# Moving work between GpSimd, ScalarE and VectorE in the first loop of a latent-attention kernel

### Which function is being tuned?

```python
# layer 1: attention over the context, no scale on the scores
x = x + softmax(layernorm(x) @ wq @ (c @ wk).T) @ (c @ wv)
# layer 2: gated selective scan over 32 tokens, 512 channels, 16 states
h = h * exp(A * d_t) + (x_t * d_t) * B          # per step of time
y_t = h @ C[0]
x = x + (sigmoid(gate) * (y + x_proj * D)) @ W_out.T + b_out
# layer 4, key side: focused feature map, then sums over the context
k = (relu(c @ Wk + bk) + 1e-6) / softplus(scale)
k = k**3 / norm(k**3) * norm(k)
kv, ksum = k.T @ v, k.sum(0)                     # per head
```

### Which lines change?

The scaling of the cubed keys moves from ScalarE to GpSimd, for the second pair of a group right behind its ratio and ahead of the cube of the next group, for the first pair right behind its ratio too. The copies of the turned probabilities (`pT`), of the turned attention (`oT`) and of the key sums (`kse`) move from VectorE to ScalarE, and two waits of PE are added for them. The diff whole:

```diff
--- before.py
+++ after.py
@@ -562,6 +562,7 @@
             pe.wait_ge(S["pj_act"], act_took("q", 2 * (G // SG) + 1))
         if G >= 2:
             pe.wait_ge(S["kse_ready"], G - 1)
+            pe.wait_ge(S["kvt_ready"], G - 1)
         if G:
             pe.wait_ge(S["p_ready"], G)
         for dc in range(DC):
@@ -597,6 +598,7 @@
 
     def pe_finish(pe, G):
         pe.wait_ge(S["gs_ready"], GB * (G + 1))
+        pe.wait_ge(S["kse_ready"], G + 1)
         if G:
             pe.wait_ge(S["kvt_ready"], G)
         fin = ps_f[:, 0:D].rearrange("p (b c e) -> p b c e", b=GB, c=DC)
@@ -790,23 +792,30 @@
                 last = act.activation(junk[:, j, :], kcube[N % RING][:, j, :], ACT.Square, accum_out=s26[p][:, 4 + 2 * k + j:5 + 2 * k + j])
             last.then_inc(S["s6_ready"], 1)
 
-    def act_normalise(act, G, pair):
-        k = 2 * G + pair
-        act.wait_ge(S["rk_ready"], k + 1)
-        act.wait_ge(S["s6_ready"], 2 * (k + 1))
-        for i in range(2):
-            N = G * GB + 2 * pair + i
-            t = kcube[N % RING]
-            for j in range(2):
-                last = act.activation(t[:, j, :], t[:, j, :], ACT.Copy, scale=rk[k % 2][:, 2 * i + j:2 * i + j + 1])
-            last.then_inc(S["kn_ready"], 1)
-
     def act_gram(act, G, b):
         N = G * GB + b
         act.wait_ge(S["g_full"], N + 1)
         if G and b == 0:
             act.wait_ge(S["fin_full"], G)
         act.activation(Gs[:, :, b, :], b3(ps_g, DC), ACT.Copy).then_inc(S["gs_ready"], 1)
+
+    def act_probabilities(act, A):
+        act.wait_ge(S["pT_full"], A + 1)
+        if A:
+            act.wait_ge(S["pv_full"], A)
+        act.activation(pT[:, :], ps_m[:, 0:2 * P], ACT.Copy).then_inc(S["pT_ready"], 1)
+
+    def act_attended(act, A):
+        act.wait_ge(S["oT_full"], A + 1)
+        if A:
+            act.wait_ge(S["o_full"], A)
+        act.activation(oT[:, :, :], b3(ps_m[:, 0:D], DC), ACT.Copy).then_inc(S["oT_ready"], 1)
+
+    def act_key_sums(act, C):
+        act.wait_ge(S["kse_full"], C + 1)
+        if C:
+            act.wait_ge(S["kst_full"], C)
+        act.activation(kse[:, :], ps_f[:, D:2 * D], ACT.Copy).then_inc(S["kse_ready"], 1)
 
     def act_query(act, s, ec):
         act.wait_ge(S["pj_full"], filled("q", 2 * s + ec))
@@ -848,7 +857,8 @@
             act_weigh(act, Z, 5)
         if C is not None:
             act_gram(act, C, 1)
-            act_normalise(act, C, 1)
+        if A is not None:
+            act_probabilities(act, A)
         if A is not None:
             act_square(act, A, 0, False)
         if J is not None:
@@ -866,6 +876,9 @@
         if J is not None:
             act_decay(act, J, 1)
             act_decay(act, J, 2)
+        if A is not None:
+            act_attended(act, A)
+        if J is not None:
             act.wait_ge(S["pj_full"], filled("gate", J))
             if J:
                 act.wait_ge(S["yg_ready"], J)
@@ -877,8 +890,7 @@
             act_weigh(act, J, 1)
         if C is not None:
             act_gram(act, C, 3)
-        if A is not None:
-            act_normalise(act, A, 0)
+            act_key_sums(act, C)
         if g == SG - 1 and sc < NS - 1:
             act_query(act, sc + 1, 0)
         if J is not None:
@@ -914,6 +926,17 @@
         pool.wait_ge(S["rat_ready"], k + 1)
         pool.tensor_tensor(rk[p][:, :], rat[p][:, 0:4], rat[p][:, 4:8], ALU.mult).then_inc(S["rk_ready"], 1)
 
+    def pool_normalise(pool, G, pair):
+        k = 2 * G + pair
+        pool.wait_ge(S["rk_ready"], k + 1)
+        pool.wait_ge(S["s6_ready"], 2 * (k + 1))
+        for i in range(2):
+            N = G * GB + 2 * pair + i
+            t = kcube[N % RING]
+            for j in range(2):
+                last = pool.tensor_scalar(t[:, j, :], t[:, j, :], rk[k % 2][:, 2 * i + j:2 * i + j + 1], 1.0, ALU.mult, ALU.mult)
+            last.then_inc(S["kn_ready"], 1)
+
     def pool_cube(pool, G, b):
         N = G * GB + b
         pool.wait_ge(S["s2_ready"], N + 1)
@@ -941,6 +964,7 @@
             pool_add(pool, Z, 4)
         if C is not None:
             pool_ratio(pool, C, 1)
+            pool_normalise(pool, C, 1)
         if A is not None:
             pool_cube(pool, A, 0)
         if Z is not None:
@@ -949,6 +973,7 @@
         if A is not None:
             pool_cube(pool, A, 1)
             pool_ratio(pool, A, 0)
+            pool_normalise(pool, A, 0)
         if J is not None:
             pool_add(pool, J, 1)
         A, C, J, Z, g, sc = at(G - 1)
@@ -1100,10 +1125,6 @@
             dve_weigh(dve, Z, 0, 1)
             dve_scan(dve, Z, 7)
         if A is not None:
-            dve.wait_ge(S["pT_full"], A + 1)
-            if A:
-                dve.wait_ge(S["pv_full"], A)
-            dve.tensor_copy(pT[:, :], ps_m[:, 0:2 * P]).then_inc(S["pT_ready"], 1)
             dve_keys(dve, A, 1)
             if A == 0:
                 v["left"].normalised(dve)
@@ -1142,11 +1163,6 @@
             dve.tensor_tensor(yg[:, Z % CB, :], yg[:, Z % CB, :], yac[:, 0, :], ALU.add).then_inc(S["y_summed"], 1)
         if J is not None:
             dve_scan(dve, J, 0)
-        if A is not None:
-            dve.wait_ge(S["oT_full"], A + 1)
-            if A:
-                dve.wait_ge(S["o_full"], A)
-            dve.tensor_copy(oT[:, :, :], b3(ps_m[:, 0:D], DC)).then_inc(S["oT_ready"], 1)
         if Z is not None:
             dve.wait_ge(S["y_summed"], Z + 1)
             dve.wait_ge(S["pj_act"], act_took("gate", Z))
@@ -1188,9 +1204,6 @@
             if C:
                 dve.wait_ge(S["kv_added"], C)
             dve.transpose(kvt[:, :, :, :].rearrange("p b c e -> p (b c e)"), ps_f[:, 0:D]).then_inc(S["kvt_ready"], 1)
-            if C:
-                dve.wait_ge(S["kst_full"], C)
-            dve.tensor_copy(kse[:, :], ps_f[:, D:2 * D]).then_inc(S["kse_ready"], 1)
         if g == 0 and 2 <= sc <= NS:
             dve_out(dve, sc - 2, 0)
         if J is not None:
```

### What does the profiler show before the change?

The page is one execution under the profiler, slowest core; times in us unless marked ns, Lnnn a source line. Parts: engine busy times, 40 slices in busy tenths (PEclk is TensorE's granted clock), DMA queues, the critical chain, the costliest instruction groups (busy, mean ns, idle before and its releaser), DMA issues. The chain is left out here.

```text
span 1792.2 us, 41870 instructions
## 1 busy us (share of the span) xinstructions
PE 1626.6 (91%) x13936; PEld 1117.8 (62%) x13967; DVE 1510.3 (84%) x2798; ACT 1498.2 (84%) x3471; POOL 1204.1 (67%) x1430
## 2 busy tenths in 40 slices
PE   7999999999999999999999853779999999999974
PEld 4666566565665666566565521557777777777752
DVE  5439999999999999999999999556888888888853
ACT  4569999999999999999999968136888888888864
POOL 2537767677676776767767654177888888878752
PEclk9999999999999999999999966898999999999976
DMA  9413122122231321223122130000000000000000
GB/s 261 133 63 118 54 85 99 54 101 83 72 111 54 107 77 60 100 77 107 54 68 81 48 117 0 15 12 8 17 18 12 17 15 15 15 15 15 12 7 13
DMA packets 54227, 107.11 MB, mean 60 GB/s; under 512 B 8401, under 2 KB 30929, under 8 KB 49233
## 3 DMA queue, kind: packets, MB, share of 16 engines
q1 hardware_dynamic: 54096, 105.51, 18.0%
HBM read 96.97 MB, written 8.52 MB: 59 GB/s over the span
## 5 line engine op out<-in xcount | busy, mean ns | idle before, releaser
L761 ACT ACTIVATE abuf<-delta,cols 128x496 f32<-128x496 f32 x512 | 331.2, 705 | 4.1 <-DVE yac L1024 3.0
L931 POOL TENSOR_TENSOR yac<-yac,gP 128x1024 f32<-128x1024 f32 x128 | 302.8, 2365 | 33.3 <-ACT gP L770 31.7
L1024 DVE TENSOR_TENSOR_SCAN gP<-abuf,ps_s 128x512 f32<-128x512 f32 x256 | 296.3, 1201 | 0.4 <-POOL yac L931 0.4
L582 PE MATMUL ps_kv<-w_k,cT 128*128 128x256 f32 x1024 | 255.4, 392 | 0.0
L594 PE MATMUL ps_kv<-kcube,cx 128*128 128x256 f32 x1024 | 249.3, 386 | 0.6 <-ACT kcube L801 0.5
L651 PE MATMUL ps_kv<-hT,w_pT 128*128 128x512 f32 x384 | 190.9, 621 | 45.3 <-ACT delta L846 35.9
L921 POOL TENSOR_TENSOR kcube<-kcube,ksq 128x512 f32<-128x512 f32 x128 | 166.1, 1298 | 93.7 <-ACT ksq L783 93.7
L594 PEld LDWEIGHTS ps_kv<-kcube,cx 128*128 128x128 f32 x1024 | 190.5, 191 | 58.9 <-issue 28.7
L582 PEld LDWEIGHTS ps_kv<-w_k,cT 128*128 128x128 f32 x1024 | 184.1, 190 | 49.1 <-issue 29.2
L770 ACT ACTIVATE gP<-gP,cols 128x512 f32<-128x512 f32 x256 | 170.2, 717 | 0.0
L911 POOL TENSOR_TENSOR rat<-s,roots 128x8 f32<-128x8 f32 x64 | 105.9, 1655 | 93.8 <-ACT junk L790 93.8
(11 more groups left out here) (327 smaller groups left out, 4056.0 us busy)
## 6 DMA issues: line engine op xcount, KB each, us to landing
cT<-in_h_ctxT SPq DMA_DIRECT2D x32, 1028.0 KB, 7.4
cx<-in_ctx SPq DMA_DIRECT2D x32, 1024.0 KB, 5.4
xT<-in_h_xT SPq DMA_DIRECT2D x8, 512.0 KB, 3.7
xcur<-in_x SPq DMA_DIRECT2D x32, 128.0 KB, 2.1
left_n<-in_ctx SPq DMA_DIRECT2D x128, 32.0 KB, 1.9
x_mid<-xb SPq DMA_DIRECT2D x16, 256.0 KB, 2.4
x_c<-x_mid SPq DMA_DIRECT2D x32, 128.0 KB, 2.0
out<-y SPq DMA_DIRECT2D x32, 128.0 KB, 1.7
```

The costliest lines, as they stand in the source:

```text
L582: last = pe.matmul(bank[:, j * D:(j + 1) * D], cT[G % 2][:, b, dc, j * P:(j + 1) * P], w_k[:, dc, :], start=False, stop=(dc == DC - 1), sk ...
L761: act.activation(abuf[q % 2][:, i, :].rearrange("p (b t) -> p b t", t=T)[:, :, 1:T], delta[J % 2][:, :].rearrange("p (b t) -> p b t", t=T) ...
L931: pool.tensor_tensor(yac[:, :, :], yac[:, :, :], pool_home(q)[:, :, :], ALU.add).then_inc(S["pacc_done"], 1)
L1024: dve.tensor_tensor_scan(dst[:, i, :], abuf[q % 2][:, i, :], ps_u[:, :], 0.0, ALU.mult, ALU.add).then_inc(S["scan_done"], 1)
```

### How fast was the old version?

| | |
|---|---|
| median of three runs | 1789.62 us (1785.12 to 1793.94) |
| span of the profiled execution | 1792.2 us |
| busy in the whole span | PE 91%, DVE 84%, ACT 84%, POOL 67% |
| busy in the 300 us from 600 to 900 us | PE 293.20, DVE 287.19, ACT 289.62, POOL 210.98 us |
| granted PE clock from 300 to 900 us | 1.00 |
| join of the partial sums (L936), first and last start | 156.6 and 1121.5 us, 32 times |

### What was expected?

PE, ACT and DVE were taken as nearly full, with GpSimd's chain ahead of VectorE's sum deciding. N - 1.4 - 1.0 gave -0.2 to -0.4 us per step, -6 to -13 us: likeliest 1783 us, range 1762 to 1809 us.

### Did it help?

The kernel now needs 1.4% more time.

The changed kernel takes 1815.49 us (median; 1809.25 to 1817.60) against 1789.17 us before: a ratio of 1.0143, 95% interval 1.0115 to 1.0170. It is slower by about 26 us. The join of the partial sums runs 32 times, first at 159.2 and last at 1150.3 us, so a step of the first loop takes 31.97 us (991.1 / 31) where it took 31.13 us: +0.84 us, 27 us over 32 steps. The whole loss lies in the first loop: from the last join to the end the profiled execution took 665.5 us, where it took 670.7 us before.

What follows compares the result with a forecast made beforehand.

Steps and rivals of the forecast that it cites:

- engines near their limit: In a steady first-loop step, PE, ACT and DVE are each busy some 96 to 98% of the time, GpSimd 70%.
- a cap of 24 us for the gain: First loop: TensorE keeps its matmuls and idles about 0.7 us per step, capping the gain near 24 us in 32 steps.
- four scalings enter the chain: Between ScalarE's fourth weighing and VectorE's output sum: GpSimd's added work delays the sum and first scan by its full length N.
- these four scalings at 2.0 to 2.2 us: N, GpSimd's added work ahead of VectorE's sum: 0.5 to 0.55 us per scaling, 2.0 to 2.2 us per step.
- The rival that it feared: GpSimd scales at its two-input rate: N 2.9 us, step +0.5 us, about 1806 us; slower by over 0.5% had chance 0.29.
- VectorE's sum at its old length: Behind GpSimd's join: the sum and first scan only start later, by N; no lengthening of the sum was counted.
- credited 1.0 us per step: ScalarE behind pair 2's decay: four scalings lost (1.7 us), two copies gained, about 1.0 us net saved per step.
- 1.4 us of slack: Ahead of pair 2's decay, which waits for the first scan: about 1.4 us of delay absorbed per step.

### Why was the prediction wrong?

The main cause of the slowdown is that the scaling of each group's second pair went into GpSimd's chain ahead of VectorE's sum of the scan's output. With that pair's scaling back on ScalarE, behind the copy of the probabilities, and everything else as changed, the kernel took 1776.5 us; with it on GpSimd, 1815.5 us; before the change, about 1789 us. Part of this, 18 us, is a collision that the longer chain brings about: with GpSimd's next cube held back until the sum was done, and the chain as long as ever, the kernel took 1797.3 us.

- **The prediction had engines near their limit and a cap of 24 us for the gain, set by TensorE's idle time.** Nothing contradicts it: the best of the kernels run gained 14 us, with TensorE busy for 295.34 of 300 us.
- **It said that four scalings enter the chain from ScalarE's fourth weighing over GpSimd's join of the partial sums to VectorE's sum, which started 0.11 us behind the join.** Right. The chain grew from 9.44 to 11.37 us, and in three of four steps VectorE waited some 1.3 us for the join.
- **It estimated these four scalings at 2.0 to 2.2 us.** They took 1.85 us (0.48 us each, on their own count). The rival that it feared, scaling at the two-input rate of 0.73 us, did not come. The Trainium skill, GPSIMD Engine Reference, section 4.1 (Engine selection), has two-input operations at about half of VectorE's speed and one-input ones at roughly line rate; the trace agrees in direction, with 0.48 us for a scaling beside 0.73 us for a two-input addition of the same shape.
- **It took VectorE's sum at its old length, whatever GpSimd did next.** This is the first step that failed. Behind the join GpSimd cubes the next tile of keys. Before the change it had to wait 1.70 us for ScalarE's squares ahead of this cube, and VectorE did its sum in that gap. The longer chain closed the gap: the next cube was ready when the join ended, started 0.10 us ahead of the sum, and in three of four steps the sum took 1.71 us instead of 0.69 us. That cost 18 us of the kernel's time. Runs on the kernel before show the mechanism by itself: a GpSimd operation that reads SBUF, put into that gap, stretched a 0.34 us operation of VectorE with two SBUF inputs to 1.00 us, until 0.14 us after the GpSimd operation's end, and made the kernel 8 us slower; one that only writes left both of VectorE's operations at 0.34 and 0.69 us and the time at 1787.7 us. The Trainium skill, SBUF — State Buffer, section "Who interferes with whom", says that a VectorE instruction with two SBUF inputs contends with a GpSimd instruction that reads SBUF but not with one that only writes it. In the section "SBUF: two separate sides" it says that of two such instructions the one that starts first has the shared ports to its end. The traces agree on both: with all eight scalings on GpSimd and the copies left on VectorE the sum was first by 0.05 us, kept its 0.69 us, and the cube took 1.76 us instead of 1.27 us. The sum, the gap of 1.70 us and the cube behind it all stood in the trace of the kernel before.
- **It credited 1.0 us per step from ScalarE's shorter list behind the first scan.** This is the second step that failed, and it holds without any collision. The prediction added up the length of the four scalings, less 1.4 us of slack ahead of the decays of pair 2, less this credit; at the measured 1.85 us that comes to -0.55 us per step. With the collision kept out the kernel lay 8 us over the one before, +0.26 us per step. In that kernel ScalarE's stretch from the fourth weighing to the end of those decays grew by 0.64 us (14.52 to 15.16 us, means of 20 steps from 300 us on), where the prediction comes to 0.45 us; the two decays wait one after the other for the first scan, 0.35 and 0.40 us. The stretch behind them shrank by only 0.41 us (17.60 to 17.19 us), where the prediction has 1.0 us. ScalarE's list did get shorter, but behind the decays its waits doubled, from 0.53 to 1.05 us per step, and 0.92 us of that is its squares of the cubed keys waiting for GpSimd's cubes; those stand behind an addition and the row statistics that VectorE delivers after its sum. With the second pair's scaling on ScalarE the same stretch shrank by only 0.27 us: ScalarE waited 1.21 us there, 0.36 us of it for the cubes, 0.60 us for TensorE and 0.25 us for VectorE, with TensorE busy for 295.34 of 300 us. So the credit was too large with the pair on either engine.
- **It gave 1783 us, with 1762 to 1809 us, and named slower through GpSimd scaling at its two-input rate as the other side, at 1806 us.** The side came true at 1815.5 us, by another way than the one named.

How the terms add up: all eight scalings on GpSimd and nothing else cost 23 us (1811.8 us). With the copies moved as well and the collision kept out it was 8 us (1797.3 us), so the copies, off VectorE, gave back about 14 us. The collision, which in that combination falls on VectorE, took 18 us again. The 21 us between 1797.3 us and the 1776.5 us of the kernel with the second pair on ScalarE lie in the stretch that holds the join and the sum: from the fourth weighing to the end of pair 2's decays ScalarE took 15.16 us per step with the pair on GpSimd and 14.43 us with it on ScalarE, and behind that 17.19 and 17.33 us. In the first stretch ScalarE waits 1.45 us for a cube, but behind that it still waits 0.35 and 0.40 us for the scan, so the wait that ends last there is the one for the scan, which the join holds back. No run took away the waits for the cubes alone.

### What carries over to other kernels?

Before work goes to an engine with idle time, find which of its idle stretches lies behind the chain that others wait for: the first pair's scaling, placed behind a GpSimd wait of 2.98 us for ScalarE, was part of a kernel that gained 14 us (together with the three copies; it was not run alone), and the second pair's, in a chain that ended 0.11 us ahead of the operation that needed it, cost 39 us between the two kernels that differ in it. An idle gap of GpSimd can also be what lets a two-input VectorE operation run; when a change closes such a gap, look at what starts beside it, and let the operation with slack come second, which one wait does. When an engine's list gets shorter, ask what its next operations wait for; time freed on one engine of a cycle comes back as waiting unless the others keep pace.

### What did the runs show that I had not expected?

- The collision is decided by tens of nanoseconds. With GpSimd first by 0.10 us, VectorE's sum took 1.71 us instead of 0.69 us. With VectorE first by 0.05 us, GpSimd's cube took 1.76 us instead of 1.27 us.
- Exchanging two neighbours in ScalarE's list, a 0.37 us copy that TensorE waits for and four scalings of 1.7 us, moved the kernel by 31 us (1807.1 to 1776.5 us).
- A wait added to GpSimd in the changed kernel, which held the next cube back until VectorE's sum was done, made it 18 us faster, though GpSimd spent up to 0.9 us per step in it.
- The steps of the first loop are not alike: in one of every four the sum does not wait for the join in the changed kernel either. A figure from one step is not that of the mean step.
